# A vision-transformer kernel: register loads by fives, queries turned earlier, the third tree's weights loaded a chunk earlier, and two copies of a block exchanged between VectorE and ScalarE

### What does this kernel compute?

```python
h = tok(x)                                   # 64 images, 37 tokens each, 256 wide
h = h + attn(layernorm(h))                   # 16 heads of 64, no softmax
h = h + ffn(layernorm(h))

def ffn(x):                                  # three trees of depth 4, each with 16 leaves
    q, k, v = fff(x, tree_q), fff(x, tree_k), fff(x, tree_v)
    return softmax(q @ k.T / sqrt(256)) @ v  # within an image

def fff(x, node_w, node_b, w1, b1, w2, b2):  # each token goes to one leaf
    cur = 0
    for _ in range(4):
        cur = 2 * cur + 1 + (x @ node_w[cur] + node_b[cur] >= 0)
    leaf = cur - 15
    return relu(x @ w1[leaf] + b1[leaf]) @ w2[leaf] + b2[leaf]   # 256 -> 64 -> 256
```

### What does the change do?

The leaf numbers are loaded five at a time, without the run-time bounds check, by VectorE and TensorE instead of one at a time by ScalarE and TensorE. VectorE copies the first-layer weights and ScalarE the outputs, where it was the other way round. The queries of the six groups are turned at steps 59, 61, ... 69 instead of 80, 84, ... 100, and queries and keys are written back over their own rows, turned. The keys of group g are turned at step 79 + 4g (before: 81 + 4g), its scores follow one step later, its probabilities are turned two steps after the scores (before: one). There are four buffers of tokens instead of three, and the third tree's weights are loaded after the store of chunk 10 (before: 11), in both kernels just ahead of the load of chunk 14.

```diff
-XS_BUFS, W_BUFS, XT_BUFS, H_BUFS, Y_BUFS = 3, 4, 3, 3, 2
+XS_BUFS, W_BUFS, XT_BUFS, H_BUFS, Y_BUFS = 4, 4, 3, 3, 2
...
-        q_in = sem("q_in")
+        q_in = [sem(f"q_in{g}") for g in range(GROUPS)]
...
+        QUERIES, KEYS, ATTEND, PROBS = range(4)
+
         def late_step(s):
-            p = s - (TREES - 1) * BLOCKS - 10
-            return (p // 4, p % 4) if 0 <= p < 4 * GROUPS else (None, None)
+            p = s - BLOCKS - 24
+            if 0 <= p < 2 * GROUPS:
+                return (p // 2, QUERIES) if p % 2 == 0 else (None, None)
+            p = s - 2 * BLOCKS - 9
+            if 0 <= p < 4 * GROUPS and p % 4 != 2:
+                return p // 4, (KEYS, ATTEND, None, PROBS)[p % 4]
+            return None, None
+
+        def turned_over(got, tiles, k):
+            return got[:, tiles, k * R:(k + 1) * R]
+
+        def leaves_of(engine, i):
+            _, found = nc.values_load_multi_w_load_instructions(
+                leaf_row[0:1, i:i + CHUNK], engines=[engine], min_val=0, max_val=LEAVES - 1,
+                skip_runtime_bounds_check_because="a sum of sixteen comparisons, with a minimum against fifteen")
+            return found
...
             for c in range(NCHUNKS):
                 store_tokens(c)
-                if c + XS_BUFS == 2 * CHUNKS:
+                if c == CHUNKS + 3:
                     sp.wait_ge(scattered[2], 16 * TILES)
                     load_weights(2)
                 if c + XS_BUFS < NCHUNKS:
...
             for t in range(TILES):
-                gather(q_got, 0, t, q_in)
+                gather(q_got, 0, t, q_in[t // GT])
...
(ScalarE)
-            def stage_weights(i):
-                tree = i // BLOCKS
-                if i % BLOCKS == 0:
-                    act.wait_ge(leaf_ready, tree + 1)
-                    act.wait_ge(w_in[tree], 32)
-                leaf = act.value_load(leaf_row[0:1, i:i + 1], min_val=0, max_val=LEAVES - 1)
-                if i >= W_BUFS:
-                    act.wait_ge(down_done, i - W_BUFS + 1)
-                nc.scalar.activation(w_sb[:, i % W_BUFS, :], w1_sb[tree][:, bass.ds(leaf * UP_PACK, UP_PACK)],
-                                     ACT.Copy).then_inc(w_staged, 1)
...
+            def y_copy(i):
+                c, at = divmod(i, CHUNK)
+                act.wait_ge(down_done, i + 1)
+                if at == 0 and c >= Y_BUFS:
+                    act.wait_ge(y_out[c % Y_BUFS], 16 * (c // Y_BUFS))
+                nc.scalar.activation(y_sb[:, c % Y_BUFS, at, :], down_ps[i % 2][:, 0:D], ACT.Copy).then_inc(y_ready, 1)
...
-            for s in range(NBLOCKS + 1):
-                if s < NBLOCKS:
-                    stage_weights(s)
-                if s >= 1:
+            for s in range(NBLOCKS + 2):
+                if 1 <= s <= NBLOCKS:
                     relu(s - 1)
+                if s >= 2:
+                    y_copy(s - 2)
...
(VectorE)
-            def y_copy(i):
-                c, at = divmod(i, CHUNK)
-                dve.wait_ge(down_done, i + 1)
-                if at == 0 and c >= Y_BUFS:
-                    dve.wait_ge(y_out[c % Y_BUFS], 16 * (c // Y_BUFS))
-                nc.vector.tensor_copy(y_sb[:, c % Y_BUFS, at, :], down_ps[i % 2][:, 0:D]).then_inc(y_ready, 1)
...
+            def stage_weights(i):
+                tree = i // BLOCKS
+                if i % BLOCKS == 0:
+                    dve.wait_ge(leaf_ready, tree + 1)
+                    dve.wait_ge(w_in[tree], 32)
+                if i % CHUNK == 0:
+                    staged_leaf[:] = leaves_of(dve.engine, i)
+                leaf = staged_leaf[i % CHUNK]
+                if i >= W_BUFS:
+                    dve.wait_ge(down_done, i - W_BUFS + 1)
+                nc.vector.tensor_copy(w_sb[:, i % W_BUFS, :], w1_sb[tree][:, bass.ds(leaf * UP_PACK, UP_PACK)]).then_inc(w_staged, 1)
...
             for s in range(NBLOCKS + 2):
                 if s < NBLOCKS:
+                    stage_weights(s)
                     tokens_copy(s)
-                if s >= 2:
-                    y_copy(s - 2)
...
(TensorE)
             def down(i):
                 tree = i // BLOCKS
...
-                leaf = pe.value_load(leaf_row[0:1, i:i + 1], min_val=0, max_val=LEAVES - 1)
+                if i % CHUNK == 0:
+                    down_leaf[:] = leaves_of(pe.engine, i)
+                leaf = down_leaf[i % CHUNK]
                 pe.wait_ge(hid_ready, i + 1)
...
+            def turn_queries(g):
+                pe.wait_ge(q_in[g], 16 * width(g))
+                if g:
+                    pe.wait_ge(qkT0_ready, g)
+                    pe.wait_ge(qkT1_ready, g)
+                turn_rows(q_got, g)
+
+            def turn_keys(g):
+                pe.wait_ge(k_in[g], 16 * width(g))
+                if g == 0:
+                    pe.wait_ge(qkT0_ready, GROUPS)
+                    pe.wait_ge(qkT1_ready, GROUPS)
+                else:
+                    pe.wait_ge(pt_ready, g)
+                turn_rows(k_got, g)
```

More of the change, by code:

```diff
@@ L74 @@
 AT_Y = AT_H + H_BUFS * B
-AT_QKT = AT_Y + Y_BUFS * CHUNK * D
-AT_SOFT = AT_QKT + 2 * KD * W
+AT_SOFT = AT_Y + Y_BUFS * CHUNK * D
 AT_PROBS = AT_SOFT + W
@@ L122, in build_program @@
         y_sb = over("y", AT_Y, [128, Y_BUFS, CHUNK, D])
-        qkT = over("qkT", AT_QKT, [128, 2, KD, W])
         soft_in = over("soft_in", AT_SOFT, [R, W])
@@ L652, in relu, with second_half @@
                                      bias=bias).then_inc(hid_ready, 1)
[L654 to L657, removed]
+            def y_copy(i):
[4 more added lines that the diff above has]
+                nc.scalar.activation(y_sb[:, c % Y_BUFS, at, :], down_ps[i % 2][:, 0:D], ACT.Copy).then_inc(y_ready, 1)
+            def second_half(got, g, turns):
+                act.wait_ge(qk_turned, turns)
                 n = width(g) * R
-                nc.scalar.activation(qkT[:, which, 1, 0:n], banks[7][:, 0:n], ACT.Copy).then_inc(qkT1_ready, 1)
+                nc.scalar.activation(turned_over(got, tiles_of(g, 0, width(g)), 1),
+                                     banks[7][:, 0:n].rearrange("p (t r) -> p t r", r=R), ACT.Copy).then_inc(qkT1_ready, 1)
             def exps(g):
@@ L673, in probs_out @@
                 nc.scalar.activation(probsT[:, g * GT * R:g * GT * R + n], banks[7][0:R, 0:n], ACT.Copy).then_inc(pt_ready, 1)
-            for s in range(NBLOCKS + 1):
-                if s < NBLOCKS:
-                    stage_weights(s)
-                if s >= 1:
+            for s in range(NBLOCKS + 2):
+                if 1 <= s <= NBLOCKS:
                     relu(s - 1)
+                if s >= 2:
+                    y_copy(s - 2)
                 g, step = late_step(s)
-                if step in (0, 1):
-                    key_copy(g, step)
-                elif step == 2:
+                if step == QUERIES:
+                    second_half(q_got, g, g + 1)
+                elif step == KEYS:
+                    second_half(k_got, g, GROUPS + g + 1)
+                elif step == ATTEND:
                     exps(g)
-                elif step == 3:
+                elif step == PROBS:
                     probs_out(g)
@@ L975, in tokens_copy, with first_half @@
                                       turned_ps[i % 2][:, 0:KD * B]).then_inc(xsT_ready, 1)
-            def y_copy(i):
-                c, at = divmod(i, CHUNK)
-                dve.wait_ge(down_done, i + 1)
-                if at == 0 and c >= Y_BUFS:
-                    dve.wait_ge(y_out[c % Y_BUFS], 16 * (c // Y_BUFS))
-                nc.vector.tensor_copy(y_sb[:, c % Y_BUFS, at, :], down_ps[i % 2][:, 0:D]).then_inc(y_ready, 1)
[L984 to L987, removed]
+            staged_leaf = []
+            def stage_weights(i):
[9 more added lines that the diff above has]
+                nc.vector.tensor_copy(w_sb[:, i % W_BUFS, :], w1_sb[tree][:, bass.ds(leaf * UP_PACK, UP_PACK)]).then_inc(w_staged, 1)
+            def first_half(got, g, turns):
+                dve.wait_ge(qk_turned, turns)
                 n = width(g) * R
-                nc.vector.tensor_copy(qkT[:, which, 0, 0:n], banks[6][:, 0:n]).then_inc(qkT0_ready, 1)
+                nc.vector.tensor_copy(turned_over(got, tiles_of(g, 0, width(g)), 0),
+                                      banks[6][:, 0:n].rearrange("p (t r) -> p t r", r=R)).then_inc(qkT0_ready, 1)
             def softmax_in(g):
@@ L1012, in _ @@
                 if s < NBLOCKS:
+                    stage_weights(s)
                     tokens_copy(s)
-                if s >= 2:
-                    y_copy(s - 2)
                 g, step_of = late_step(s)
-                if step_of in (0, 1):
-                    query_copy(g, step_of)
-                elif step_of == 2:
+                if step_of == QUERIES:
+                    first_half(q_got, g, g + 1)
+                elif step_of == KEYS:
+                    first_half(k_got, g, GROUPS + g + 1)
+                elif step_of == ATTEND:
                     softmax_in(g)
-                elif step_of == 3:
```

(28 more changed lines are left out.)

### What does the profiler show before the change?

One profiled execution on the slowest core, in us unless ns is written; L12 is line 12 of the kernel. 1 busy time (PEld: TensorE's weight loads), 2 busy tenths in 40 slices (PEclk: granted clock), 3 DMA queues, 4 the chain that ended last, 5 costly groups with the idle time before them and its releaser, 6 DMA issues.

```text
span 706.3 us, 12406 instructions
## 1 busy us (share of the span) xinstructions
PE 589.1 (83%) x4535; PEld 526.3 (75%) x4535; DVE 390.5 (55%) x870; ACT 234.7 (33%) x524; POOL 203.7 (29%) x171
## 2 busy tenths in 40 slices
PE   4699999999999999999999986007888869777653
PEld 4699999998999899989999884006767757766532
DVE  5684667466656757485757664504555545455322
ACT  4361334133412342233323331003444434454300
POOL 2140013002300321031007410577774603700073
PEclk9899999999999999999999998558999999999867
DMA  9799002000010001000000007137897996541245
GB/s 323 254 388 389 15 1 71 10 1 1 9 72 1 1 1 40 1 2 0 2 1 1 1 7 238 60 94 243 279 273 245 281 273 220 177 154 39 75 133 152
DMA packets 56693, 79.95 MB, mean 113 GB/s; under 512 B 4249, under 2 KB 47625, under 8 KB 56057
## 3 DMA queue, kind: packets, MB, share of 16 engines
q1 hardware_dynamic: 50300, 64.02, 28.0%
q0 software_dynamic: 6336, 15.15, 6.9%
HBM read 41.54 MB, written 37.62 MB: 112 GB/s over the span
## 4 chain that ended last, share of the span: by engine, by line
PE 71%; DVE 7%; POOL 6%; DMA 6%; issue 5%; ACT 3%; SPq 1%; ACTq 0%; POOLq 0%; DVEq 0%
PE bank L1091 14%; PE bank L1132 8%; PE bank L1080 8%; PE bank L1049 7%; PE bank L1313 7%; PE bank L1104 7%; PE bank L1300 5%; PE bank L1120 5%; POOL xs L506 3%; PE bank L1290 3%; POOL over_v_got L510 3%; DMA over_xs<-xs 2%; PE bank L1161 1%; PE bank L1327 1%; PE bank L1337 1%
## 5 line engine op out<-in xcount | busy, mean ns | idle before, releaser
L1091 PE MATMUL bank<-sb_xT,sb_arena 128*128 128x448 f32 (+1 forms) x576 | 120.5, 355 | 3.4 <-DVE sb_v_sb L753 2.1
L561 ACT ACTIVATE sb_q_pad<-bank,sb_cols_sb 64x448 fp32r<-64x448 f32 (+1 forms) x96 | 57.5, 599 | 159.2 <-PE bank L1091 158.6
L1091 PEld LDWEIGHTS bank<-sb_xT,sb_arena 128*128 128x128 f32 x576 | 98.8, 189 | 12.8 <-issue 3.8
L763 DVE SCALAR_TENSOR_TENSOR sb_q_pad<-bank,sb_cols_sb,sb_q_pad 64x448 fp32r<-64x448 f32 (+1 forms) x96 | 61.8, 644 | 65.2 <-ACT sb_q_pad L561 64.0
L1313 PE MATMUL bank<-over_w,over_hid 65*128 x210 | 71.7, 424 | 11.2 <-issue 8.3
L982 DVE COPY over_y<-bank 128x256 f32<-128x256 f32 x105 | 44.6, 424 | 64.3 <-PE bank L1313 64.3
L1290 PE MATMUL bank<-sb_id_sb,over_xs 128*128 128x128 f32 x210 | 41.9, 283 | 43.3 <-DMA over_xs<-xs 43.3
L506 POOL DMA_INDIRECT xs<-over_xn_all,sb_x_raw x66 | 62.3, 944 | 40.8 <-DVE sb_x_raw L961 21.0
L1132 PE MATMUL bank<-sb_arena,sb_pairT 128*112 128x256 f32 x528 | 73.6, 287 | 0.0
L1132 PEld LDWEIGHTS bank<-sb_arena,sb_pairT 128*112 128x112 f32 x528 | 64.5, 175 | 6.1 <-issue 0.4
L1080 PE MATMUL bank<-sb_arena,sb_xT 128*112 128x256 f32 x528 | 67.7, 285 | 1.5 <-DVE sb_xT L746 1.4
(11 more groups left out here) (108 smaller groups left out, 883.3 us busy)
## 6 DMA issues: line engine op xcount, KB each, us to landing
xs<-sb_xT SPq DMA_DIRECT2D x3, 4480.0 KB, 26.1
over_xs<-xs SPq DMA_DIRECT2D x21, 640.0 KB, 6.8
ys<-over_y SPq DMA_DIRECT2D x21, 640.0 KB, 4.2
sb_x_raw<-x SPq DMA_DIRECT2D x11, 672.0 KB, 6.2
sb_h_all<-weights SPq DMA_DIRECT2D x9, 512.0 KB, 5.9
over_w<-w SPq DMA_DIRECT2D x3, 1056.0 KB
over_w<-w SPq DMA_DIRECT2D x3, 1040.0 KB
out<-over_out SPq DMA_DIRECT2D x5, 448.0 KB, 3.7
```

What stands on the lines that cost most here:

```text
L561: last = nc.scalar.activation(q_pad[rows, 0, j % 2, 0:nt, half, :], qk_banks(nt, j)[0][rows, 0:nt * R].rearrange("p (t r) -> p t r", r=R), ...
L763: last = nc.vector.scalar_tensor_tensor(q_pad[rows, 1, j % 2, 0:nt, half, :], qk_banks(nt, j)[0][rows, 0:nt * R].rearrange("p (t r) -> p t ...
L1091: last = nc.tensor.matmul(bank[:, 0:nt * R], in_w(at, k, 128 * j, 128, a), xT[:, b, k, 0:nt * R], start=(n == 0), stop=(n == 5))
```

### How fast was the old version?

| | us |
|---|---|
| time, median of 3 | 709.89 |
| the profiled execution's own time | 708.35 |
| its span | 706.3 |
| TensorE busy | 589.1 (83%) |
| VectorE busy | 390.5 (55%) |
| ScalarE busy | 234.7 (33%) |
| GpSimd busy | 203.7 (29%) |
| mean granted TensorE clock | 0.934 |
| first block's tokens copied to the last chunk's store, about | 480 to 666.6 |
| the rest, v gathered and weighed | 39.4 |

### Faster or slower?

Run time stayed within half a per cent, down by 0.42%.

| | before | after |
|---|---|---|
| time, median of 20 runs each, us | 708.87 | 707.31 |
| ratio of after to before, 95% interval | | 0.9958 (0.9937 to 0.9978) |
| span of the profiled execution, us | 706.3 | 705.6 |

The change makes the kernel faster by 0.42%, 3 us; the ratio goes by the means of the runs, 709.4 and 706.4 us, and the medians lie only 1.6 us apart. The time lies inside the range that was given, but 702 had been named, a gain of 8. The two profiled executions lie only 0.7 us apart, so the rows show which waits went and which came, not the whole difference of the times.

What follows compares the result with a forecast made beforehand. The prediction took TensorE to set the pace in the block stage, so only its waits counted: 709.9 - 5.3 (chunk 14's tokens) + 3.5 (keys) - 2 (probabilities) - 4 (register loads) = 702 us, range 694 to 711.

Steps and rivals of the forecast that it cites:

- the case that came, within half a per cent: Whole kernel: time within 0.5% of before, chance 0.22, against 0.64 for faster and 0.14 for slower by over 0.5%.
- The exchange only moves work between two engines that have room.: Block stage: exchanging the copies between VectorE and ScalarE only moves work, as TensorE sets the pace; no term in the sum.
- Register loads by fives and without checks: minus 4.: Whole block stage: loading leaf numbers by fives without bounds checks cuts issue waits and delayed blocks, minus 4 us.
- The way named for the other side: TensorE and VectorE: five loads no longer hide behind a matmul, 0.5 us more per 21 chunks; with later keys, near 714.
- The wait of 5.3 us for chunk 14's tokens goes.: TensorE at chunk 14: tokens issued behind the third tree's weights come one chunk earlier, so the wait goes, minus 5.3 us.
- The earlier keys add 3.5 us.: First gathered keys: asked for two blocks earlier with no query turn between, so TensorE waits about 3.5 us more.
- The extra block before the probabilities: minus 2.: TensorE's six waits for probabilities, 11.0 us: an extra block between lets it do about half a block more, minus 2 us.

### Why was the prediction wrong: the loads by fives cost, and the exchange paid?

The kernel became 0.42% faster (0.22 to 0.63%), where 702 us, 1.1% less, had been forecast; the case that came, within half a per cent, had been given 0.22. The main cause of the measured outcome is two effects of opposite sign. Handing the weights' copy to VectorE and the outputs' copy to ScalarE gains: alone in the kernel before it gave 0.58% (0.28 to 0.89%), and the change without it was 0.69% slower than the kernel before. Loading the leaf numbers five at a time loses nearly as much: with single loads, all else as changed, the kernel took 700.35 us, a ratio of 0.9877, so that gathering the loads costs 0.8% of the time, some 6 us. The remaining parts of the change together come to about 0.65% by subtraction (1.23 less 0.58; less than that if the exchange is put at the 1.1% by which its undoing raised the changed kernel) and were not taken apart. That 707 us still lies inside the range of 694 to 711 is luck: a gain of the exchange that had been put at nothing made up for a loss where a gain had been forecast.

Step by step (a chunk is five blocks):

- *The exchange only moves work between two engines that have room.* This failed. Busy time over ten blocks, 7.56 and 6.75 us of 13, says nothing of the order on an engine. On ScalarE a register load and a weights' copy stood ahead of the relu, and in the changed order behind the exponentials as well; when the exchange was undone, TensorE was seen to wait 2.14 us for a weights' copy that had four exponentials ahead of it, and from 603 to 667 us its waits ahead of the first layer came to 11.6 us instead of 5.5.
- *Register loads by fives and without checks: minus 4.* This failed, and it is the step that cost the forecast. Up to 603 us TensorE came to wait 7.9 us for the turned tokens, against 1.1 with single loads. From the first turned block to block 60 the kernel before took 84.0 us, 81.8 with the exchange alone, 75.6 with unchecked single loads and all else changed, 83.8 with the loads by fives. So nearly all of the 8.4 us that the single loads stood below the kernel before by block 60 were given back by gathering them; with VectorE's loads taken away the stretch took 76.5 us. The way named for the other side, that five loads in a row hide no longer, some 0.5 us more a chunk, is what happened, on VectorE above all: a load of five held that engine for 1.05 to 2.55 us where it stood on the chain of waits, and the 8.2 us lost by block 60 are 0.7 a chunk. Its 714 us did not come, since the rest of the change gained. The missing check is 0.17 us a load (152 and 18 ns of register work and assertion behind each checked load on ScalarE and TensorE); how much of the gain of the single loads it is, and how much the fourth token buffer, was not tried.
- *The wait of 5.3 us for chunk 14's tokens goes.* The wait went, but the stretch grew no shorter: blocks 65 to 70 took 11.7 us with three query turns in them, against 11.4 before without. The transfer of the weights came to stand ahead of a store instead: the store of chunk 11 took 13.04 us, ScalarE waited 4.5 us for its buffer, and TensorE 1.93 us for the relu behind it and then ran at the lower clock. With a third output buffer these blocks took 8.8 us, and the kernel 703.78 us. The forecast had followed one queue's loads and not the stores in the same queue.
- *The earlier keys add 3.5 us.* The mechanism was right: TensorE stood ready for the first keys at 596.8 us instead of 600.1, the keys landed at 600.8 instead of 601.5, and the wait grew from 1.4 to 4.0 us, 2.6 more. With keys, scores and probabilities at their old steps it was still 3.9, but there the keys landed only at 604.4; what the two blocks are worth by themselves stays open.
- *The extra block before the probabilities: minus 2.* Not settled. From 603 to 667 us TensorE's waits fell from 12.4 to 8.9 us, but its busy time rose from 50.44 to 53.49 us, although five query turns had left that stretch, at a granted clock of 0.87 against 0.95. A group without disturbance took 9.14 us from its scores' softmax to the next one's, and 9.41 at its shortest with the old steps, 0.27 less, near the third of a microsecond that the forecast implies. But others of the changed kernel took 10.97 and 12.45, with a register load or the lower clock in them. With the old steps the median was 703.65 us, an interval too wide to tell.

On the lower clock: from 572 to 575 us of the changed kernel the granted clock was 1.00, that is 2.4 GHz; after TensorE's wait of 1.93 us it was 0.56 from 581.4 to 583 and 0.50, or 1.2 GHz, from 583 to 585, and 0.99 from 585 to 587. From 606 to 650 us it was 0.88, where it had been 0.96. Why more of the later half ran at the lower level than before was not tried.

### What carries over to other kernels?

Gathering small blocking steps into one batch pays only where the batch still fits into the slack of the engine that does it; a step that hides one at a time can stand on the chain five at a time. Ask of a helper engine not how busy it is but what stands in its queue ahead of the work that the bounding engine wants next. When a large transfer is moved earlier, look through everything that its queue carries afterwards, stores and their buffers too.

### What did the runs show of the hardware?

A load of leaf numbers from SBUF into registers blocks its engine's queue: behind one of 2.16 us on the chain VectorE's next copy began only when it had ended. It takes an uneven time: single loads 282 ns in the median on ScalarE (273 to 1274) and 311 on VectorE (298 to 1498), loads of five, each one instruction, 1286 on VectorE (591 to 2956). What makes the same load so much longer at times was not tried. The Trainium skill, on the page "DMA: Bandwidth & Descriptors", section "Latency and other measured facts", gives a floor of about 600 ns for a `tensor_load` and says that the compiler unrolls four of them to spread it. The single loads here took about half of that figure in the median: the trace disagrees, and the measurement decides. Gathering took five loads from 1.56 us to 1.29 and did not pay here, since the load of five no longer hid.

The copies ran at different speeds on the two engines: the first-layer weights, 128x132 within SBUF, took 236 ns on VectorE and 312 on ScalarE (means of 105); the outputs, 128x256 from PSUM, 424 ns on VectorE and 382 on ScalarE. So the exchange gave each engine the copy that it does faster, 0.12 us a block in sum. The Trainium skill, "VectorE: DVE Perf Modes", section "Why PSUM operands drop a tier", says that the double rate needs both of VectorE's SBUF read ports and that an operand in PSUM holds an fp32 copy to the single rate. These four durations fit it in that VectorE is ahead of ScalarE within SBUF and behind it from PSUM, but they do not show it, since the two copies differ in size.
